# Sorted expert groups of a head taken ten at a time in every second pass, gathered over the next two, and a value split in four pieces instead of three

## The diff under test

All ten groups of head h-1 run at the end of pass (h, 0), none in pass (h, 1). GpSimd gathers the first batch row's share in pass (h, 1) and the second's in pass (h+1, 0). The two register loads of 20 expert numbers each both stand ahead of the transposes of the pass. The ten groups use eight staging slots in reverse order, with one semaphore for each slot. In a pass without groups the second half of the context rows is transposed within the projection of the next pass. The split of the values has four pieces: the former second one, tiles 4 to 6, becomes tiles 4 and 5, done before the last score tile, and tile 6. In pass (7, 1) the output weights are rounded in the score part.

```diff
-        PIECES = [slice(0, GT), slice(GT, TB - 1), slice(TB - 1, TB)]
+        PIECES = [slice(0, GT), slice(GT, TB - 2), slice(TB - 2, TB - 1), slice(TB - 1, TB)]
...
         def groups(h, b):
...
-            return [(h - 1) * NGS + b * NGB2 + k for k in range(NGB2)]
+            return [(h - 1) * NGS + k for k in range(NGS)] if h > 0 and b == 0 else []
+
+        def rows_follow(h, b):
+
+            return 0 <= h < SH and not groups(h, b)
...
+        def stores_of(slot_used, heads_done):
+
+            per_head = sum(stage_of(k) == slot_used for k in range(NGS))
+            return 16 * per_head * heads_done
 
         def stage_of(G):
-            head, k = divmod(G, NGS)
-            return k % (TB if head == SH - 1 else NGB2)
+            return TB - 1 - G % NGS % TB
...
# GpSimd, the order of a head
+                    if h > 0:
+                        scatter(h - 1, 1)
                         if h > 1:
                             gather(h - 2, 1, 0)
+                        split_o_lo(h - 1)
+                        if h > 1:
+                            gather(h - 2, 1, 1)
+                    if h < H - 1:
+                        scatter(h, 0)
+                        if h > 0:
+                            gather(h - 1, 0, 0)
+                        split_next(h)
+                        if h > 0:
+                            gather(h - 1, 0, 1)
                 gather(H - 2, 0, 0)
                 gather(H - 2, 1, 0)
                 split_o_lo(H - 1)
...
# TensorE
-                            need(pe, rows_done, 4 * min(p, B * SH))
+                            need(pe, rows_done, 4 * min(p, B * SH) - (2 if rows_follow(*divmod(p - 1, B)) else 0))
+                        elif i == 2 and rows_follow(*divmod(p - 1, B)):
+                            rows_turn(*divmod(p - 1, B), 1)
...
                         if mine:
-                            experts = experts_of(mine[:NGB2])
+                            experts = experts_of(mine[:NGB2]) + experts_of(mine[NGB2:])
...
                         for k, G in enumerate(mine):
-                            if k == NGB2:
-                                experts = experts_of(mine[NGB2:])
                             mix(h, b, k, G, experts)
...
# ScalarE
+                    need(act, staged_out[t], stores_of(t, h - 1 + b))
                     act.wait_ge(max_done, h * NT + b * TB + t + 1)
...
+                            if t == TB - 3:
+                                split_values(h, b, 1)
+                            if (h, b) == (H - 1, 1) and t < PC:
+                                round_o(h, t)
...
# VectorE
+                        if i == 1 and rows_follow(*divmod(h * B + b - 1, B)):
+                            scaled_rows(*divmod(h * B + b - 1, B), 1)
...
+                            if (kind, t) == ("scores", TB - 2):
+                                split_values(h, b, 1)
```

More of the change, by code:

```diff
@@ L688, in build @@
         mix_high = sem("mix_high")
-        stored_low = sem("stored_low")
-        stored_high = sem("stored_high")
+        staged_out = [sem(f"staged_out{i}") for i in range(TB)]
         gathered1 = [sem(f"gathered1_{b}") for b in range(B)]
@@ L737, in sort_bank, with rows_bank @@
             return bank_of(turn, 0) if k == 2 else bank_of(pair[1], k)
-        def rows_bank(g):
-            return bank_of(pair[0], 0) if g == 0 else bank_of(turn, 1)
+        def rows_bank(h, b, g):
+            if g == 0:
+                return bank_of(pair[0], 0)
+            return bank_of(turn, 1) if groups(h, b) else bank_of(ctxp, 0)
         def mix_banks(k):
@@ L749, in groups @@
         def groups(h, b):
[L751 to L754, removed]
-            return [(h - 1) * NGS + b * NGB2 + k for k in range(NGB2)]
+            return [(h - 1) * NGS + k for k in range(NGS)] if h > 0 and b == 0 else []
+        def rows_follow(h, b):
+            return 0 <= h < SH and not groups(h, b)
         def groups_before(h, b):
             return sum(len(groups(i, j)) for i in range(H) for j in range(B) if (i, j) < (h, b))
-        def stored_before(h, b):
-            done = [G % NGS for i in range(H) for j in range(B) if (i, j) < (h, b) for G in groups(i, j)]
-            return 16 * sum(k < NGB2 for k in done), 16 * sum(k >= NGB2 for k in done)
+        def stores_of(slot_used, heads_done):
+            per_head = sum(stage_of(k) == slot_used for k in range(NGS))
+            return 16 * per_head * heads_done
         def stage_of(G):
-            head, k = divmod(G, NGS)
-            return k % (TB if head == SH - 1 else NGB2)
+            return TB - 1 - G % NGS % TB
         EARLY = {9: 0, 12: 1}
@@ L804, in store_group @@
                                  attn[:, stage_of(G), :].rearrange("p (j d) -> p j d", d=D)).then_inc(
-                        stored_low if G % NGS < NGB2 else stored_high, 16)
+                        staged_out[stage_of(G)], 16)
                 sp.wait_ge(zero_ready, 1)
@@ L892, in gather @@
                 def gather(h, b, s):
-                    pool.wait_ge(stored_low, 16 * NGB2 * (h + 1))
-                    pool.wait_ge(stored_high, 16 * NGB2 * (h + 1))
+                    for i in range(TB):
+                        pool.wait_ge(staged_out[i], stores_of(i, h + 1))
                     if s == 0:
@@ L915, in _ @@
                 for h in range(H):
[L916 to L920, removed]
-                        if h > 1:
[L922 to L927, removed]
+                    if h > 0:
+                        scatter(h - 1, 1)
+                        if h > 1:
                             gather(h - 2, 1, 0)
-                            gather(h - 2, 0, 1)
+                        split_o_lo(h - 1)
+                        if h > 1:
                             gather(h - 2, 1, 1)
-                        elif h > 1:
-                            gather(h - 2, b, 1)
+                    if h < H - 1:
[5 more added lines that the diff above has]
+                            gather(h - 1, 0, 1)
                 gather(H - 2, 0, 0)
@@ L993, in scores @@
                         need(pe, mix_low, groups_before(h, b))
+                        need(pe, rows_done, 4 * min(p, B * SH))
                         if (h, b) == (H - 1, 1):
@@ L1047, in sort_turn @@
                     for j in range(GS):
-                        last = nc.tensor.transpose(sort_bank(G % NGS % NGB2 if G // NGS < SH - 1 else G % NGS)
+                        last = nc.tensor.transpose(sort_bank(G % NGS)
                                                    [:, j * P:(j + 1) * P], sorted_ctx[:, G % LOADS, j, :], ident[:, :])
@@ L1058, in rows_turn @@
                     for j in range(GT):
-                        last = nc.tensor.transpose(rows_bank(g)[:, j * P:(j + 1) * P],
+                        last = nc.tensor.transpose(rows_bank(h, b, g)[:, j * P:(j + 1) * P],
                                                    ctxT[:, (g * GT + j) * P:(g * GT + j + 1) * P], ident[:, :])
@@ L1094, in mix @@
                             j = half * (GS // 2) + i
-                            e = experts[k % NGB2 * GS + j]
+                            e = experts[k * GS + j]
                             tokens = slice(j * P, (j + 1) * P)
@@ L1167, in _ @@
                                 rows_turn(h, b, 1)
-                        if not mine and h < SH:
-                            rows_turn(h, b, 1)
                 for i in range(1, 2 * NT):
@@ L1245, in sort_split @@
                     need(act, mix_ready, 2 * (G - SPLITS + 1))
-                    k = G % NGS % NGB2 if G // NGS < SH - 1 else G % NGS
+                    k = G % NGS
                     nc.scalar.activation(sortT_hi[:, G % SPLITS, :], sort_bank(k), ACT.Copy).then_inc(sort_hi, 1)
                 def mixed(k, G):
-                    if stage_of(G) < k:
-                        act.wait_ge(stored_low, 16 * NGB2 * (G // NGS + 1))
+                    if k >= TB:
+                        act.wait_ge(staged_out[stage_of(G)], stores_of(stage_of(G), G // NGS) + 16)
                     act.wait_ge(mix_ready, 2 * G + 1)
@@ L1292, in _ @@
                             if u == LAG + 1:
-                                split_values(h, b, 1)
+                                split_values(h, b, 2)
                             if u - ROUND_FROM in range(PC):
-                                if h == H - 1:
-                                    round_o(h - 1 + b, u - ROUND_FROM)
-                                elif b == 1:
+                                if b == 1 and h < H - 1:
                                     round_v(h + 1, u - ROUND_FROM)
-                                elif h > 0:
+                                elif b == 0 and h > 0:
                                     round_o(h - 1, u - ROUND_FROM)
@@ L1303, in _ @@
                             if u == TB:
-                                split_values(h, b, 2)
+                                split_values(h, b, 3)
```

(8 more changed lines are left out.)

## What the kernel has to compute

```python
gate_v = _get_sel_gate(x, sel_v_w, rs)          # [B,S,H,E], two non-zero entries per token and head
gate_o = _get_sel_gate(x, sel_o_w, rs)
q = jnp.einsum('bsd,hpd->bhsp', x, q_w.reshape(H, P, D))
k = jnp.einsum('bsd,hpd->bhsp', x, k_w.reshape(H, P, D))
xv = jnp.einsum('bsd,hedp->bshep', x, v_w.reshape(H, E, D, P))
v = jnp.einsum('bshep,bshe->bhsp', xv, gate_v)
att = jax.nn.softmax(jnp.einsum('bhqp,bhkp->bhqk', q, k) * SCALE, axis=-1)
ctx = jnp.einsum('bhqk,bhkp->bqhp', att, v)
weighted = ctx[:, :, :, None, :] * gate_o[..., None]
out = jnp.einsum('bshep,hepd->bsd', weighted, o_w.reshape(H, E, P, D))   # B=2, S=1024, H=8, E=8, P=128, D=256
```

## Baseline

| what | value |
|---|---|
| time, median of 3 runs | 1422.19 us (1420.12 to 1423.38) |
| the profiled execution | 1422.2 us, span 1420.4 us |
| PE busy | 1308.7 us (92%) |
| DVE, ACT, POOL busy | 985.7, 673.7, 754.8 us |
| mean granted TensorE clock | 0.958 of full speed |
| one head from the second on | 138 us |
| start of the last dense products | 1185.1 us into the span |

### Profiler output for the unedited kernel

How to read it: one execution, slowest core, us unless ns; L and a number is a source line. 1 busy time by engine, 2 the same in 40 slices (tenths; PEclk the granted TensorE clock), 3 DMA queues, 4 the chain that set the end, 5 groups by cost and what they waited for, 6 DMA issues and landing times. The chain is left out here.

```text
span 1420.4 us, 19787 instructions
## 1 busy us (share of the span) xinstructions
PE 1308.7 (92%) x6922; PEld 1090.3 (77%) x6922; DVE 985.7 (69%) x1981; ACT 673.7 (47%) x1321; POOL 754.8 (53%) x631
## 2 busy tenths in 40 slices
PE   8159999999999999999999999999999999658898
PEld 7138787888888888888888787878888887556788
DVE  4967676767676777777676767676868577469852
ACT  4004363636363646454554545454646445235542
POOL 3400414223666667576857675767476878843300
PEclk9569999999999999999999999999999999877989
DMA  6132011221554456354726372637264953220000
GB/s 180 53 107 78 31 38 52 78 94 61 148 126 105 104 135 169 62 137 101 189 42 172 67 195 36 179 61 199 38 169 88 268 77 60 30 71 1 16 15 31
DMA packets 166373, 137.14 MB, mean 97 GB/s; under 512 B 12644, under 2 KB 161412, under 8 KB 166276
## 3 DMA queue, kind: packets, MB, share of 16 engines
q1 hardware_dynamic: 126852, 91.81, 20.9%
q0 software_dynamic: 39424, 44.07, 17.6%
HBM read 74.98 MB, written 60.82 MB: 96 GB/s over the span
## 5 line engine op out<-in xcount | busy, mean ns | idle before, releaser
L901 POOL DMA_INDIRECT acc<-out_sorted,slot x224 | 346.1, 1545 | 66.2 <-issue 64.1
L1341 DVE SCALAR_TENSOR_TENSOR part_v<-pair,gates_v,part_v 128x128 f32<-128x128 f32 x768 | 216.8, 343 | 140.9 <-ACT part_v L1191 140.9
L887 POOL DMA_INDIRECT ctx_sorted<-rows,slot x224 | 217.6, 971 | 153.1 <-DVE rows L1403 87.5
L1367 DVE TENSOR_TENSOR attnT_lo<-turn,attnT_hi 128x512 fp32r<-128x512 f32 x256 | 174.9, 688 | 64.0 <-ACT attnT_hi L1215 61.9
L1191 ACT ACTIVATE part_v<-pair,gates_v 128x128 f32<-128x128 f32 x256 | 81.7, 364 | 280.8 <-PE pair L980 280.8
L1215 ACT ACTIVATE attnT_hi<-turn 128x512 fp32r<-128x512 f32 x256 | 151.3, 598 | 77.4 <-PE turn L1023 72.9
L980 PE MATMUL pair<-wv_lo,yT_hi 128*128 128x512 f32 x512 | 162.5, 399 | 0.0
L980 PE MATMUL pair<-wv_hi,yT_hi 128*128 128x512 f32 x512 | 162.1, 398 | 0.0
L980 PE MATMUL pair<-wv_hi,yT_lo 128*128 128x512 f32 x512 | 161.1, 396 | 0.0
L1023 PEld LDWEIGHTS turn<-ident,attn 128*128 128x128 f32 x1024 | 125.5, 140 | 34.8 <-DVE attnT_lo L1367 5.2
L1023 PE MATMUL turn<-ident,attn 128*128 128x128 f32 x1024 | 151.5, 273 | 0.0
(11 more groups left out here) (287 smaller groups left out, 2935.0 us busy)
## 6 DMA issues: line engine op xcount, KB each, us to landing
out_sorted<-attn SPq DMA_DIRECT2D x70, 512.0 KB, 5.2
sorted_ctx<-ctx_sorted SPq DMA_DIRECT2D x70, 256.0 KB, 4.3
raw<-in_L_ffn_v_w_dram SPq DMA_DIRECT2D x16, 512.0 KB, 5.4
raw<-in_L_ffn_o_w_dram SPq DMA_DIRECT2D x8, 1024.0 KB, 9.7
ctx_sorted<-zeros SPq DMA_DIRECT2D x2, 2560.0 KB, 13.0
ctx_sorted<-rows,slot POOLq DMA_INDIRECT x224
acc<-out_sorted,slot POOLq DMA_INDIRECT x224, 3.9
acc<-in_x_dram SPq DMA_DIRECT2D x4, 512.0 KB, 5.3
```

The lines of the kernel that those rows point to most:

```text
L887: nc.gpsimd.indirect_dma_start(out=ctx_sorted[h % 2], out_offset=bass.IndirectOffsetOnAxis(ap=slot[:, s, h, b * TB + t:b * TB + t + 1], ax ...
L901: nc.gpsimd.indirect_dma_start(out=acc[:, n, :], out_offset=None, in_=out_sorted[h % 2], in_offset=bass.IndirectOffsetOnAxis(ap=slot[:, s, ...
L1341: ins = nc.vector.scalar_tensor_tensor(out=part_v[:, n % RING, j, :], in0=value_banks(t)[:, e * P:(e + 1) * P], scalar=gates_v[:, n, h, e: ...
L1367: nc.vector.tensor_tensor(attnT_lo[:, u % PT, :], bank_of(turn, n), f32(attnT_hi[:, u % PT, :]), ALU.subtract).then_inc(turn_done, 1)
```

## Forecast, written ahead of the run

TensorE was taken to bound the passes and GpSimd the end: 15.6 us of waits removed against 13 us of bare loads, so 2 to 3 us, plus about 4 at the end, some 7 us less: 1415 us, range 1403 to 1425.

## On the chip

Slower: a run takes 0.73% more time than it did.

The kernel with the change takes 1432.93 us (median of 10 runs, 1423.69 to 1436.85), the kernel before 1421.92 us (10 runs, 1420.12 to 1424.17): 1.0073 times as long, 95% interval 1.0058 to 1.0087. It is slower by 11 us. Its runs also scatter over 13 us, those of before over 4 us.

A forecast was written before the change was run, and what follows sets the result against it.

The forecast's parts named there:

- TensorE is the limit: Through the passes, up to 1185 us, TensorE sets the time; engines' work stays the same, only its waits and the end change.
- TensorE's 11.0 us of waits: In the passes, TensorE's waits for the low part of the values; splitting tiles 4 and 5 earlier should remove 11.0 us.
- The bare register load: TensorE's wait at a register load between groups; the change should remove it, 3.2 us.
- the rows' wait: TensorE's wait for the context in the two passes without groups; the change should remove it, 1.4 us.
- Two register loads ahead of the transposes: Between fifth exponential and first transpose, 5.0 us hide only one load; 1.5 to 2.5 us bare in seven heads, say 13.
- GpSimd's earlier gathers: At the end, eight gathers leave GpSimd's last queue, so the first merge ends some 4 us earlier than 1213.5.
- The strongest way to the other side: Loads bare 3.2 us in seven heads, 22 us, and extra split delaying transposes: 1426 us; slower by over 0.2% had 0.15.
- the other case that was named: TensorE's queue runs further ahead and hides both register loads: 1405 us; no chance of its own given.
- its own terms, 15.6 and 4 us: Waits removed from TensorE's passes, together 15.6 us, and the earlier first merge at the end, about 4 us.

## Afterwards

### Why the prediction was wrong

1415 us was predicted (1403 to 1425), faster than before with a chance of 0.68; the kernel with the change takes 1432.93 us, 1.0073 times as long as before. The direction was wrong. Below, a pass (h, b) is the attention of head h for batch row b, the mix is the product of the sorted context rows with the output weights, and hold means that a VectorE operation lasts until GpSimd's subtractions end.

The main cause of the loss: ten sorted groups in a row ask 7.7 MB of the DMA engines, beside the scatter and the last gathers; in the 21 us of the mix of pass (3, 0) the engines were full for most of the time and moved 6.3 MB. The groups come late from DRAM, and TensorE, which sets the time, waits 11.2 us for them, where it had no such wait. A head from the second to the seventh takes 140.4 instead of 138.1 us. Passes (1, 0) to (6, 0) together take 18.3 us more than six times pass (7, 0), which runs ten groups without these waits: 11.2 us of it are the waits, 2.8 us a longer hold in pass (2, 0), some 1.6 us a fall of the granted clock in pass (4, 0) (an estimate: 0.93 over 23 us), and some 2.7 us are in no one row.

With the grouping alone (the value split as it was) the kernel took 1430.3 us, 1.0052 times before. With half of each store's columns left out of the changed kernel and the order of transfers kept, the waits fell to 1.5 us, but the time only to 1430.3 us, as TensorE then waited 8.7 us more behind VectorE's hold. With that hold taken away in both kernels (GpSimd's subtractions later), the change still loses: 1426.4 us, with the weights' load behind the stores, against 1417.0 us. With half of each store's columns left out of the former it took 1407.9 us: 18.5 us by bytes alone. The kernel before was not run with half stores; it had no wait for sorted groups that they could remove.

Step by step:

1. *TensorE is the limit, and the grouping keeps the engines' work the same.* True of the engines. The transfers' placing was not priced at all, and that is the step that failed. The same bytes, now in every second pass, met a limit that they had not met in halves: a store took a median of 7.6 us to land in the mix of pass (3, 0), and of 5.2 us over the kernel before. That pass (7, 0) had run ten groups without such a wait before was no proof. It has no scatter, and with the scatter held out of the mix of the other passes their waits fell from 11.2 to 4.4 us. It still has none of these waits after the change, though the DMA engines are full in it too (busy share 1.01 over 1116 to 1138 us), and takes 78.6 us, while passes (1, 0) to (6, 0) take 80.2 to 83.5 us.

2. *With the piece of the value split cut to a third, TensorE's 11.0 us of waits for it go.* The wait went by name and came back as 10.5 us for attnT_lo, the low part of the transposed weights, which VectorE writes next. The premise, that the size of the piece made it, was wrong. VectorE's split reads both operands from SBUF and waits until a running subtraction of GpSimd is done. Three tiles take 0.55 us without one and 1.40 us beside one; one tile takes 0.28 us without and 1.13 us, or 3.92 us, beside them. In the kernel before, with GpSimd's subtractions moved behind VectorE's gates in all passes but the last and the split left in three pieces, the wait fell from 11.0 to 0.7 us and the time to 1417.0 us, 0.9965 times before. With the weights of the last head rounded earlier, GpSimd's four subtractions in pass (7, 1) run back to back for 5.6 us and hold one merge of values for 3.95 us instead of 0.79 us. TensorE then waits 2.8 us, where it waited 0.7 us, and its granted clock is 0.60 of full speed over 1178 to 1182 us, right behind that wait: some 1.6 us more by an estimate from these two figures. Together that is about the 3.5 us by which this pass got longer.

3. *The bare register load and the rows' wait go, 3.2 and 1.4 us.* Right: both are gone, pass (7, 0) takes 78.6 instead of 82.5 us and the two passes of head 0 are 3.1 us shorter together.

4. *Two register loads ahead of the transposes don't fit in 5.0 us and cost 13 us.* Wrong by all of it. The transposes start 5.0 us after the fifth exponential in both kernels, right behind the last score product. The 3.2 us seen bare between two groups was taken for the length of a load that starts after that exponential; the runs don't show when the loads run or how long they take when hidden.

5. *GpSimd's earlier gathers win about 4 us at the end.* They did come earlier, GpSimd even waits 10.7 us for the first outputs. But the outputs come at one token tile in 2.8 us, and the merges follow them: the first eight end 26.1 us after the first output instead of 26.8 us, and the last 62.2 us after it in both. The gain was 0.7 us and was lost again in the second half.

The strongest way to the other side that was named, bare loads and a later last maximum at 1426 us, is not what happened. The loads were hidden, as in the other case that was named, but the 1405 us given for it did not follow (its own terms, 15.6 and 4 us off 1422.2, add up to 1402.6 us): the waits that it took away came back and the burst was not in it.

The two causes hid each other. With the scatter out of the mix alone, the waits for sorted groups fell from 11.2 to 4.4 us while those for attnT_lo rose from 10.5 to 19.0 us: 1429.8 us. With GpSimd's subtractions later alone, those for attnT_lo went to nothing while those for sorted groups rose to 29.4 us: 1435.3 us. Only with both treated, by leaving out half of the stored columns, did the time fall below that of before. No kernel with the ten groups and whole stores that was run is as fast as the one before. Whether VectorE is held through one or three subtractions differs from pass to pass, by 2.8 us each in TensorE's wait. That may be behind the spread of 13 us between the times of the changed kernel (1423.7 to 1436.9 us), but no run isolates it, and what decides between one and three is not shown.

### What to carry to other kernels

Moving work between stages moves its transfers too: add up the bytes of the new busy stretch, with what the other queues do in it, and hold them against the fullest stretch that the trace shows, even where the total is unchanged. Before a wait is blamed on the size of an operation, compare that operation's duration with one of the same shape elsewhere in the trace; 1.40 us in most passes against 0.55 us in the first would have shown ahead of the change that the piece was not too large but held up. And a repair that delays an engine moves its transfers as well, so try causes together before one is called harmless.

### What the runs showed of the hardware that was not expected

- A VectorE operation with both inputs in SBUF can be held through several GpSimd operations in a row and not only through the one that runs: 3.92 us for a 128x128 subtraction of 0.28 us, to the end of three GpSimd subtractions of 1.3 us each, in one pass (h, 0) of the changed kernel, in four with the scatter held out of the mix and in four with half of each store left out. In the other passes where such a split met a subtraction it got in after one.
- Two loads of 20 registers each ahead of the transposes left no trace in TensorE's time, though one load between two groups had cost 3.2 us bare.
- In the mix of pass (4, 0) of the changed kernel the granted clock of TensorE was 0.93 of full speed over 697 to 720 us, a mean over its two levels (1.2 and 2.4 GHz), in the mixes of the other passes 1.00. Over 710 to 714 us it was 0.65, right behind a wait of 1.9 us for a sorted group. It was 0.60 over 1178 to 1182 us, behind the wait of 2.8 us, and in the kernel before 0.61 over 1118 to 1122 us, behind the bare register load of 3.2 us. Behind the wait of 3.1 us at 402 us of the changed kernel it stayed at 1.00 (400 to 410 us), so these rows do not say that such a wait is enough.
